# Six bf16 products with zeros per group, ahead of a wait of TensorE, in two phases

## The diff under test

A tile of zeros, 128 x 512 in bf16, is made once. A function `fill` multiplies it with its own first 128 columns, into a given bank. In `project` and in `pool_rows` six such products of 512 columns go into bank 6, which the products behind them overwrite. In both functions the waits that make bank 6 free come first, then the six products, then the wait for the input. `project` and `pool_rows` run once per group.

```diff
+        self.still = ctx.enter_context(nc.sbuf_tensor("still", [P, 512], BF16))
...
+def fill(pe, chip, bank, times):
+
+    for _ in range(times):
+        pe.matmul(bank, chip.still[:, 0:P], chip.still[:, :], start=True, stop=True)
...
                 pool.memset(chip.neg_half[:, :], -0.5).then_inc(filled, 1)
+                pool.memset(chip.still[:, :], 0.0).then_inc(filled, 1)
...
                 def project(g):
-                    pe.wait_ge(o_t_done, g + 1)
                     pe.wait_ge(k_out, min(g + 4, GROUPS))
                     reuse(pe, res_done, g)
+                    fill(pe, chip, bank[6][:, :], 6)
+                    pe.wait_ge(o_t_done, g + 1)
...
                 def pool_rows(i, h):
+                    reuse(pe, feats_done, i * 2)
+                    fill(pe, chip, bank[6][:, :], 6)
                     pe.wait_ge(pick_two_done, i + 1)
                     pe.wait_ge(e_kept, i + 1)
-                    reuse(pe, feats_done, i * 2)
```

## What the kernel has to compute

```python
# layer 0, feed-forward part: attention of 4 heads over 128 positions, per n
def _mha(x, w, b, ow, ob):
    q, k, v = jnp.split(x @ w.T + b, 3, axis=-1)          # 4 heads of 32
    scores = jnp.einsum('nhld,nhmd->nhlm', q, k) / np.sqrt(HD)
    attn = jax.nn.softmax(scores, axis=-1)
    o = jnp.einsum('nhlm,nhmd->nhld', attn, v)            # -> o_t in the kernel
    return o @ ow.T + ob                                  # -> the projection
y1 = _ln(x + _mha(x, ...), ln1_g, ln1_b)

# layer 1, attention part, per batch entry (64 x 64), e = layernorm(x), c = ctx
Sim = (e @ w1)[:, :, None] + (c @ w2)[:, None, :] + jnp.einsum('bid,bjd->bij', e * w3, c) + b_sim[0]
hq_hat = jnp.einsum('bij,bjd->bid', softmax(Sim, axis=2), c)
Batt = softmax(jnp.max(Sim, axis=2), axis=1)              # -> pick
hc_bar = jnp.einsum('bi,bid->bd', Batt, e)                # -> pool_rows
hcq = concatenate([e, hq_hat, e * hq_hat, e * hc_hat]) @ W_qv + b_qv
```

## Where the time went without the edit

| | |
|---|---|
| time, median of 3 runs | 3042.07 us (3031.39 to 3042.82) |
| profiled execution | 3039.58 us, its span 3037.7 us |
| TensorE busy (matmul) | 2386.4 us, 79% |
| VectorE busy | 1971.9 us, 65% |
| ScalarE busy | 1351.1 us, 44% |
| GpSimd busy | 1205.2 us, 40% |
| attention of layer 0, 131 to 365 us | TensorE 195.24 us busy, VectorE 191.61 us, granted clock 0.83 |
| mixing of layer 1, 631 to 830 us | TensorE 158.84 us busy, VectorE 143.82 us, granted clock 0.81 |

### Its profile

How to read it: one execution, slowest core, us unless ns; L and a number is a source line. 1 busy time by engine, 2 the same in 40 slices (tenths; PEclk the granted TensorE clock), 3 DMA queues, 4 the chain that set the end, 5 groups by cost and what they waited for, 6 DMA issues and landing times. The chain is left out here.

```text
span 3037.7 us, 63854 instructions
## 1 busy us (share of the span) xinstructions
PE 2386.4 (79%) x21496; PEld 1897.0 (62%) x21496; DVE 1971.9 (65%) x6380; ACT 1351.1 (44%) x2285; POOL 1205.2 (40%) x1253
## 2 busy tenths in 40 slices
PE   3588788858779999999968888609994688878676
PEld 0355544447767887788746666509994466667655
DVE  6588668867667667776648878720002588874588
ACT  1366400023256665666547656304441466654332
POOL 2355313211055554455521244553332566634611
PEclk9988789968889999999979989759997799998888
DMA  4400001132100000000020010012222111100001
GB/s 141 144 15 19 27 30 38 35 126 63 36 1 1 1 1 1 0 0 0 1 83 16 18 32 30 30 48 63 71 71 59 47 37 41 35 2 10 6 21 35
DMA packets 125750, 108.95 MB, mean 36 GB/s; under 512 B 15388, under 2 KB 105654, under 8 KB 124600
## 3 DMA queue, kind: packets, MB, share of 16 engines
q1 hardware_dynamic: 106552, 80.51, 8.5%
q0 software_dynamic: 8192, 16.79, 1.9%
q10 hardware_dynamic: 10752, 8.39, 0.8%
HBM read 70.52 MB, written 35.13 MB: 35 GB/s over the span
## 5 line engine op out<-in xcount | busy, mean ns | idle before, releaser
L1346 POOL TENSOR_TENSOR l1ffn_hid<-l1ffn_act 128x512 f32<-128x512 f32 x256 | 330.5, 1293 | 340.4 <-ACT l1ffn_act L1487 311.7
L1628 DVE SCALAR_TENSOR_TENSOR l1ffn_acc<-bank,l1ffn_w,l1ffn_acc 128x128 f32<-128x128 f32 x960 | 269.1, 343 | 150.2 <-PE bank L1431 142.9
L1431 PEld LDWEIGHTS bank<-l_w_ahead,l1ffn_hid 128*128 128x128 f32 x2048 | 264.9, 191 | 67.6 <-issue 49.2
L1431 PE MATMUL bank<-l_w_ahead,l1ffn_hid 128*128 128x128 f32 x2048 | 271.7, 276 | 36.8 <-DVE l1ffn_acc L1628 36.4
L1484 ACT ACTIVATE l1ffn_act<-scores,l1ffn_b 128x512 f32<-128x512 f32 x256 | 176.1, 688 | 202.3 <-PE scores L214 202.1
L2719 DVE COPY l2ffn_y<-bank 128x512 f32<-128x512 f32 x34 | 23.5, 691 | 243.1 <-PE bank L2624 243.1
L2340 DVE TENSOR_REDUCE l_top<-scores 128x16 f32<-128x1024 f32 x128 | 155.1, 1212 | 33.6 <-PE scores L2171 32.3
L2272 ACT ACTIVATE l_probs_t<-bank 128x512 f32<-128x512 f32 x256 | 139.0, 595 | 82.6 <-PE bank L229 82.4
L212 PE MATMUL scores<-l1ffn_z_high,l1ffn_w_high 128*128 128x512 f32 x384 | 173.6, 452 | 0.0
L2343 DVE TENSOR_TENSOR l_probs<-scores,l_top 128x1024 f32<-128x1024 f32 x128 | 156.7, 1225 | 13.0
L951 DVE SCALAR_TENSOR_TENSOR l0moe_acc<-scores,l0moe_w_now,l0moe_acc 128x128 f32<-128x128 f32 x512 | 137.7, 343 | 35.7 <-PE scores L899 35.7
(11 more groups left out here) (436 smaller groups left out, 6116.7 us busy)
## 6 DMA issues: line engine op xcount, KB each, us to landing
l2ffn_xs<-scratch_l_in SPq DMA_DIRECT2D x136, 64.0 KB, 1.8
scratch_l_out<-l2ffn_y SPq DMA_DIRECT2D x34, 256.0 KB, 2.3
x_all<-scratch_x SPq DMA_DIRECT2D x32, 256.0 KB, 3.8
l_ctx_t<-in_ctx_t SPq DMA_DIRECT2D x32, 256.0 KB, 3.0
l_w_ahead<-in_l_w SPq DMA_DIRECT2D x3, 2048.0 KB, 12.0
x_all<-in_x SPq DMA_DIRECT2D x16, 256.0 KB, 3.0
l0mix_ctx<-in_ctx SPq DMA_DIRECT2D x16, 256.0 KB, 3.2
scratch_x<-l0mix_x_out ACTq DMA_DIRECT2D x16, 256.0 KB, 2.3
```

Of the source, the lines that this page charges most:

```text
L1346: pool.tensor_tensor(hid[:, e % K], act1[:, e % K], act3[:, e % K], ALU.mult)\
L1431: mm = pe.matmul(bank[5 + k][:, t * D:(t + 1) * D], hid[:, e % K, t * P:(t + 1) * P], w2[:, e, :], start=True, stop=True)
L1628: mm = v.scalar_tensor_tensor(out=acc[:, t, :], in0=y, scalar=w[:, h, t, e:e + 1], in1=before, op0=ALU.mult, op1=ALU.add)
```

## A guess before measuring

The prediction took layer 0's attention to be bound by a loop of score products, maximum and exponentials, TensorE and VectorE both nearly full. Its terms summed as 3042 + 16 - 14 = 3044 us, range 3020 to 3063 us.

## On the chip

Change in run time: +0.32%.

| | before | after |
|---|---|---|
| time, median | 3040.35 us (3031.39 to 3045.36, 16 runs) | 3049.2 us (3044.96 to 3055.95, 16 runs) |
| ratio | | 1.0032, 95% interval 1.0023 to 1.0041 |
| profiled execution | 3039.58 us | 3058.72 us |
| attention: last score products begin at | 348.4 us | 373.4 us |
| experts between the two phases: from there to the first similarity products | 285.5 us | 291.1 us |

The changed kernel is about 10 us slower (0.0032 x 3040). The profiled execution after is slower than each of the 16 that were timed, so its stages tell more than its total. Two changed stages move in opposite directions: attention loses 25.0 us, mixing gives 12.6 us back. The 5.6 us of the experts lie in code that the change does not touch; the experiments show how much that stage scatters by itself.

The account below looks back on a forecast made before the run.

Parts of the forecast that it names:

- The wait for o_t at the projection is no wait; here the products are added work.: Layer 0's attention, projection: TensorE never waits for o_t there; the 1.76 us wait stands two slots later, untouched by the products.
- About 1.0 us per group, 16 us in all.: Layer 0's attention: of about 1.28 us of products, about 1.0 us per group reaches the end, 16 us over 16 groups.
- In the mixing they fit into the wait for ctx_t and keep the clock up: 14 us back.: Layer 1's mixing: products free inside the 2.31 us transfer wait; groups at 10.2 instead of 11.1 us, about 14 us back.
- The rival that a denser queue would keep the attention's clock up: Layer 0's attention: half-clock cost of 1.7 us per group returns, 27 us, about 3017 us; chance 0.20 for over 0.5% faster.

## Review

### Why the prediction was right in sum and mis-sized one term

**The main cause.** The kernel became slower because the six products ahead of the projection in layer 0's attention were put where TensorE has no idle time, so that their work came on top, and because the half clock took more of the attention than before, 99 us for 76 us. With these products alone the kernel took 3063.57 us against 3036.19 us, 27 us more; the attention ended 25 us later, with or without the products of layer 1. The products in layer 1's mixing gave about half of it back: alone they took the kernel from 3036.19 to 3022.01 us. 27 less 14 is 13 us; the kernel with both was 10 us slower (ratio 1.0032), which these two differences, each known to within 5 to 7 us, allow.

**"The wait for o_t at the projection is no wait; here the products are added work."** Right. The projection's o_t has long been there, two slots after ScalarE took it out of its bank; what stops TensorE, for 1.4 to 1.8 us per group, is the wait for that bank to come free again, ahead of the value products. With the change that wait was as long as before and the clock still fell to 0.50. With the same six products moved ahead of the z transposes, close to that wait, the wait shrank to 0.5 us or less and the clock stayed at 1.00 from 190 to 292 us, and the kernel became 0.5% faster.

**"About 1.0 us per group, 16 us in all."** This term was mis-sized: it measured 1.73 us per group (17.07 us for 15.34 us in the mean of twelve; the first and last groups lost less) and 25 us in all. Two things were missed. The larger is that the prediction kept the clock as it was. It did not stay: before, every second group had a half-clock stretch of only 3.5 us, afterwards all had 6.75 to 7 us, 99 us in the attention for 76 us. The smaller is the slack taken off the work. In the changed kernel the stretch from the first v product to VectorE's next maximum grew by 1.1 us, from 3.0 us (240.04 to 243.04 us) to 4.1 us (251.07 to 255.17 us), and at full clock the six products cost 1.29 us per group, all of their work (15.44 us for 14.15 us with and without them, the clock held up by other products). Over the whole attention they cost 16.3 us at full clock, as its first and last groups lose less. So the 16 us were close for the work alone, a smaller slack and cheaper ends cancelling by luck, and the clock is most of what was missed. In a group, by subtraction, 1.1 to 1.3 of the 1.73 us are work and the remaining 0.4 to 0.6 us are the clock. The groups give the same split: one with a long stretch took about 15.9 us before and 17.07 us after, about 1.2 us more; one with a short stretch took 14.8 us, 1.1 us less than its neighbour, and there are none left, which is 0.55 us in the mean. What chooses the length of a stretch was not isolated; with three products instead of six there were still long and short stretches, in another pattern, and a group lost only 0.4 us.

**"In the mixing they fit into the wait for ctx_t and keep the clock up: 14 us back."** Right in mechanism, and in size partly by luck. The wait shrank from 2 us to about 1 us, the distance between groups went to 10.0 to 10.3 us in ten of fifteen, and the stage from 165.0 to 152.4 us, 12.6 us. The 14 us were reached by taking all fifteen distances from a mean of 11.1 to 10.2 us. But the first two, 6.7 and 8.0 us, did not change, and the other thirteen fell from 11.6 to 10.6 us, as some slow ones remained (up to 13.3 us). The two errors nearly cancel. In all traces without these products the stage took 161.0 to 172.6 us, in both with them 152.2 and 152.4 us. The reordered waits without the products did not shorten it (172.6 us).

Of the clock, the Trainium skill, page "TensorE: Matmul & The Clock Gate", section "HAM oscillation — how this bites in real kernels", describes a loop whose wait for a transfer, of about 3 to 5 us there, drops the clock, so that each pass starts slow again, and advises to arrange the loop so that TensorE stays at full clock. The mixing before shows such a loop, and there shorter waits were enough: at the end of the wait of 1.62 us, which ended at 703.84 us, and behind it the clock was 0.50 (703 to 707 us).

**The sum.** 16 - 14 = 2 us were forecast with a time of 3044 us, 10 us were measured with 3049.2 us, inside the range. The time came close because the attention's term is small beside the kernel; it was forecast at 16 us for 25 us. The rival that a denser queue would keep the attention's clock up did not come true for this change. It did for the other place, where the products removed the idle time itself, though not in its size: 27 us were reckoned, at 1.7 us for a stretch of 3.5 us in each group. With 12 us of half clock left of 76 us, over 60 us less, a group took 14.15 us for 15.34 us and the attention ended 11.4 us sooner, so a microsecond of half clock cost about 0.2 to 0.3 us and not half of one.

**What scatters.** The experts between the two phases are untouched code, and took from 279.7 to 291.1 us in eight traces, with 57 to 85 us at half clock. So the 5.6 us that they lost in the profiled execution are no effect that can be put on the change.

### What to carry to other kernels

Products that are there to keep TensorE busy are free only where TensorE is idle just behind them; find that place by the idle time in the timeline, not by the name of a wait in the code, as the wait that reads like the long one may long be fulfilled. The same copy out of a bank can be waited for twice, once by the reader of the copy and once by the writer who needs the bank again, and here only the second wait took time. To price such work apart from its effect on the clock, hold the clock up by other means and add it then. The two places that gained, ahead of the z transposes and in the mixing, were not run together.

### What the runs showed of the hardware

With waits of 1.4 to 1.8 us per group in an otherwise nearly full queue TensorE's clock halved, in the wait or just behind it, for 3.5 to 7 us; with the wait at 0.5 us or less the clock stayed at 1.00 over 102 us. The granted clock took two levels, 1.00 (2.4 GHz) and 0.50 (1.2 GHz); the Trainium skill, page "TensorE: Matmul & The Clock Gate", section "What's actually happening", states the same two levels, with the lower as the default and activity as what releases it. Products of a tile of zeros did count as such activity: with them the clock held.

A bf16 product of 512 columns took 1.30 / 6 = 0.217 us at full clock. The same page states 215.7 ns from start to start in the section "Wait — 56ns, not 53.3ns?"; the trace agrees.

A loop and the clock's ups and downs can settle into a fixed pattern: groups of about 15.9 and 14.8 us in turn before, of 17.0 to 17.1 us in all but one after. A small addition can so cost more or less than its work: three products cost 0.4 us of a group for about 0.65 us of work (one run), six cost 1.73 us for 1.3 us.
